# The last expert step and the closing output stage of a gated attention and expert block, run in two column halves

### What is the reference?

```python
def ffn(x, norm_scale, wg, bg, w1, b1, w2, b2):
    xf = x.reshape(-1, shape[-1])
    xn = xf * jax.lax.rsqrt(jnp.mean(xf * xf, axis=-1, keepdims=True) + EPS) * norm_scale
    logits = xn @ wg + bg
    vals, idx = jax.lax.top_k(logits, K)
    gates = jax.nn.softmax(vals, axis=-1)
    gate_full = jnp.einsum('tke,tk->te', jax.nn.one_hot(idx, E, dtype=gates.dtype), gates)
    h = jnp.einsum('th,ehd->etd', xn, w1) + b1[:, None, :]
    a = jnp.minimum(h[..., ::2], LIMIT)
    b = jnp.clip(h[..., 1::2], -LIMIT, LIMIT)
    s = a * jax.nn.sigmoid(ALPHA * a) * (b + 1.0)
    y = jnp.einsum('eti,eih->eth', s, w2) + b2[:, None, :]
    t = jnp.einsum('eth,te->th', y, gate_full)
    return x + t.reshape(shape)
...
x = x + jnp.tanh(g_xattn[0]) * attention(ctx_2048, _layernorm(x, axis=-1), L0_xattn_b, itok_Bx1_68_817)
x = x + jnp.tanh(g_ffn[0]) * ffn(_layernorm(x, axis=-1), ...)
```

### What does the change do?

In step 63 (the last) VectorE writes `hid` in two halves of 256 columns and ScalarE `hidh` in two; GpSimd makes the low part of the first half, VectorE that of the second. The last down product is made by halves, three matmuls of 256 columns each. The closing copy, transposes, scale-and-add and store are made by halves too, and the transposes go to two other PSUM banks instead of into the bank they come from. The last down product signals once, after both halves. The other groups are as they were, and so is the other work.

```diff
--- before.py
+++ after.py
@@ -44,6 +44,8 @@
 GATES_BY_PE = 8
 GATE_SLOTS = 8
 RING = 3
+LAST_STEP = E * G - 1
+HALF = N // 2
 CLIPS_BY_ACT = (1, 4, 6, 9, 12, 14)
 EARLY_BATCHES = B - GROUP
 
@@ -201,7 +203,7 @@
 
         ysb_ready, oT_done, outb_ready, stored = sems("ysb_ready oT_done outb_ready stored")
 
-        gate_rows_ready, gates_stored, b1top_ready, clip_step = sems("gate_rows_ready gates_stored b1top_ready clip_step")
+        gate_rows_ready, gates_stored, b1top_ready, clip_step, hidl_last_ready = sems("gate_rows_ready gates_stored b1top_ready clip_step hidl_last_ready")
         gate_in = [sem(f"gate_in{slot}") for slot in range(GATE_SLOTS)]
 
         block = stack.enter_context(nc.Block())
@@ -332,9 +334,13 @@
                 load_gate(k)
                 if k >= 2 * E and k % E == E - 1:
                     store_out(k // E - 2)
-            for n in (G - 2, G - 1):
-                store_out(n)
-            sp.wait_ge(stored, 16 * G)
+            store_out(G - 2)
+            for j in range(2):
+                sp.wait_ge(outb_ready, G + j)
+                first = (G - 1) * GROUP + j * (GROUP // 2)
+                sp.dma_start(out_rows[:, bass.ds(first, GROUP // 2), :],
+                             outb[:, first * D:(first + GROUP // 2) * D].rearrange("p (b d) -> p b d", d=D)).then_inc(stored, 16)
+            sp.wait_ge(stored, 16 * (G + 1))
 
 
         @block.gpsimd
@@ -437,7 +443,8 @@
 
                     k = E * n + e
                     pool.wait_ge(hidh_ready, k + 1)
-                    nc.gpsimd.tensor_tensor(hidl[e % HID_SLOTS][:, :], hid[k % RING][:, :], hidh[e % HID_SLOTS][:, :],
+                    c = slice(0, HALF if k == LAST_STEP else N)
+                    nc.gpsimd.tensor_tensor(hidl[e % HID_SLOTS][:, c], hid[k % RING][:, c], hidh[e % HID_SLOTS][:, c],
                                             ALU.subtract).then_inc(hidl_ready, 1)
                     if first and e + EARLY_EXPERTS < E:
                         expert_lo(e + EARLY_EXPERTS)
@@ -632,8 +639,16 @@
                         expert_hi(e + EARLY_EXPERTS)
 
             def tail(n):
-                hidden_hi(n, E - 1)
-                collect(n)
+                e = E - 1
+                act.wait_ge(down_done, LAST_STEP + 1 - HID_SLOTS)
+                for j in range(2):
+                    act.wait_ge(hid_ready, LAST_STEP + 1 + j)
+                    nc.scalar.activation(hidh[e % HID_SLOTS][:, at(j, HALF)], hid[LAST_STEP % RING][:, at(j, HALF)],
+                                         ACT.Copy).then_inc(hidh_ready, 1)
+                act.wait_ge(down_done, LAST_STEP + 1)
+                act.wait_ge(oT_done, n)
+                for j in range(2):
+                    nc.scalar.activation(ysb[:, at(j, HALF)], p_y[n % 2][:, at(j, HALF)], ACT.Copy).then_inc(ysb_ready, 1)
 
             act.wait_ge(b1_ready, 1)
             act.wait_ge(b1top_ready, 1)
@@ -927,6 +942,11 @@
                         dve.wait_ge(lin_ready, k + 1)
                         nc.vector.scalar_tensor_tensor(hid[k % RING][:, :], p_hb(k)[:, :], W_SCALE * (1.0 - LIMIT),
                                                        gated[par][:, :], ALU.add, ALU.mult).then_inc(hid_ready, 1)
+                    elif k == LAST_STEP:
+                        for j in range(2):
+                            nc.vector.scalar_tensor_tensor(hid[k % RING][:, at(j, HALF)], p_hb(k)[:, at(j, HALF)],
+                                                           W_SCALE * (1.0 + LIMIT), gated[par][:, at(j, HALF)],
+                                                           ALU.min, ALU.mult).then_inc(hid_ready, 1)
                     else:
                         nc.vector.scalar_tensor_tensor(hid[k % RING][:, :], p_hb(k)[:, :], W_SCALE * (1.0 + LIMIT),
                                                        gated[par][:, :], ALU.min, ALU.mult).then_inc(hid_ready, 1)
@@ -937,8 +957,19 @@
                     if first and e == LAST_GATES + 1:
                         evacuate_gates(2)
 
+            def tail(n):
+                c, slot = at(1, HALF), (E - 1) % HID_SLOTS
+                dve.wait_ge(hidh_ready, LAST_STEP + 2)
+                nc.vector.tensor_tensor(hidl[slot][:, c], hid[LAST_STEP % RING][:, c], hidh[slot][:, c],
+                                        ALU.subtract).then_inc(hidl_last_ready, 1)
+                for j in range(2):
+                    dve.wait_ge(oT_done, G + j)
+                    c = slice(n * N + j * HALF, n * N + (j + 1) * HALF)
+                    nc.vector.scalar_tensor_tensor(outb[:, c], (p_y[(n + 1) % 2], bank[0])[j][:, 0:HALF], out_scale[:, 0:1],
+                                                   res[:, c], ALU.mult, ALU.add).then_inc(outb_ready, 1)
+
             dve.wait_ge(res_ready, B)
-            run_groups(dve, group, finish)
+            run_groups(dve, group, tail)
 
 
         @block.tensor
@@ -1166,10 +1197,27 @@
                     elif not first:
                         down(n - 1, E + e - LAG)
 
+            def last_down(n):
+                e, slot = E - 1, (E - 1) % HID_SLOTS
+                w = slice(e * D, (e + 1) * D)
+                for j in range(2):
+                    c = at(j, HALF)
+                    pe.wait_ge((hidl_ready, hidl_last_ready)[j], (LAST_STEP + 1, 1)[j])
+                    last = product(p_y[n % 2][:, c], w2h[:, w], w2l[:, w], hidh[slot][:, c], hidl[slot][:, c], False, j == 1)
+                last.then_inc(down_done, 1)
+
             def tail(n):
-                for e in range(E - LAG, E):
+                for e in range(E - LAG, E - 1):
                     down(n, e)
-                tokens_out(n)
+                last_down(n)
+                pe.wait_ge(outb_ready, n)
+                pe.wait_ge(gated_ready, LAST_STEP + 1)
+                for j in range(2):
+                    pe.wait_ge(ysb_ready, G + j)
+                    for c in range(GROUP // 2):
+                        last = nc.tensor.transpose((p_y[(n + 1) % 2], bank[0])[j][:, c * S:(c + 1) * S],
+                                                   ysb[:, at(j * (GROUP // 2) + c, S)], idf[:, :])
+                    last.then_inc(oT_done, 1)
 
             pe.wait_ge(b2_ready, 1)
             run_groups(pe, group, tail)
```

### What does the profiler show before the change?

One profiled execution on the slowest core, in us unless ns is written; L12 is line 12 of the kernel. 1 busy time (PEld: TensorE's weight loads), 2 busy tenths in 40 slices (PEclk: granted clock), 3 DMA queues, 4 the chain that ended last, 5 costly groups with the idle time before them and its releaser, 6 DMA issues.

```text
span 274.0 us, 5936 instructions
## 1 busy us (share of the span) xinstructions
PE 233.7 (85%) x2009; PEld 119.3 (44%) x2009; DVE 228.8 (83%) x571; ACT 204.5 (75%) x417; POOL 147.4 (54%) x247
## 2 busy tenths in 40 slices
PE   0569888889999887564799999999999999999982
PEld 0335555555555554353234433344444444444430
DVE  4865999999999988285899999979988898988971
ACT  3535888888888885444898975888888789878870
POOL 2952455555666553336177676646655665655561
PEclk9999999999999997555799999999999999999999
DMA  3557900000000000000079373444453464753201
GB/s 68 170 145 218 321 13 4 2 4 0 2 2 2 5 2 0 2 1 1 14 120 148 52 147 120 150 141 111 139 139 135 108 167 140 150 121 132 62 0 38
DMA packets 19021, 22.59 MB, mean 82 GB/s; under 512 B 2816, under 2 KB 11312, under 8 KB 18992
## 3 DMA queue, kind: packets, MB, share of 16 engines
q1 hardware_dynamic: 18416, 22.21, 31.4%
q10 hardware_dynamic: 576, 0.01, 0.1%
HBM read 21.03 MB, written 1.18 MB: 81 GB/s over the span
## 4 chain that ended last, share of the span: by engine, by line
PE 41%; DVE 40%; issue 8%; POOL 6%; ACT 3%; DMA 1%; POOLq 0%; DVEq 0%; ACTq 0%
DVE bank L696 11%; PE bank L1103 10%; PE bank L1105 10%; PE bank L1104 10%; DVE bank L911 4%; DVE q2T L738 2%; PE bank L978 2%; DVE xn L681 2%; DVE x1s L723 2%; POOL hidl L440 2%; DVE bank L715 2%; DVE gated L916 2%; PE bank L1004 2%; POOL sel L410 1%; DVE gated L921 1%
## 5 line engine op out<-in xcount | busy, mean ns | idle before, releaser
L440 POOL TENSOR_TENSOR hidl<-hid,hidh 128x512 f16<-128x512 f32 x64 | 73.4, 1159 | 54.5 <-ACT hidh L587 54.5
L1103 PE MATMUL bank<-xh,w1h 128*128 128x512 f16 x128 | 49.2, 384 | 1.9 <-DVE hid L931 1.9
L587 ACT ACTIVATE hidh<-hid 128x512 f16<-128x512 f32 x64 | 40.1, 626 | 13.9 <-DVE hid L931 13.5
L1104 PE MATMUL bank<-xh,w1l 128*128 128x512 f16 x128 | 49.0, 383 | 0.0
L1105 PE MATMUL bank<-xl,w1h 128*128 128x512 f16 x128 | 49.0, 383 | 0.0
L485 ACT ACTIVATE prob<-bank 128x512 f32<-128x512 f32 x64 | 38.3, 598 | 12.8 <-PE bank L989 12.6
L696 DVE TENSOR_REDUCE bank<-bank 128x4 f32<-128x512 f32 x64 | 42.5, 684 | 3.3 <-PE bank L968 3.3
L620 ACT ACTIVATE bank<-bank,b1a 128x512 f32<-128x512 f32 x56 | 36.6, 654 | 8.3 <-PE bank L1105 7.9
L921 DVE SCALAR_TENSOR_TENSOR gated<-bank,call 128x512 f32<-128x512 f32 x56 | 38.1, 680 | 1.4 <-ACT bank L620 1.4
L911 DVE TENSOR_SCALAR bank<-bank,b1b 128x512 f32<-128x512 f32 x46 | 34.4, 749 | 0.0
L931 DVE SCALAR_TENSOR_TENSOR hid<-bank,gated 128x512 f32<-128x512 f32 x46 | 31.8, 691 | 1.6
(11 more groups left out here) (136 smaller groups left out, 438.4 us busy)
## 6 DMA issues: line engine op xcount, KB each, us to landing
call<-gates_dram SPq DMA_DIRECT2D x56, 256.0 KB, 3.4
call<-in_ctx_dram SPq DMA_DIRECT2D x16, 128.0 KB, 2.2
w1f<-in_L_ffn_w_dram SPq DMA_DIRECT2D x1, 2048.0 KB, 9.8
xall<-in_x_dram SPq DMA_DIRECT2D x16, 64.0 KB, 2.1
out_dram<-outb SPq DMA_DIRECT2D x4, 256.0 KB, 3.6
gates_dram<-gate_rows SPq DMA_DIRECT2D x16, 8.0 KB, 1.4
b2r<-in_L_ffn_b_dram SPq DMA_DIRECT2D x2, 8.0 KB, 2.9
len_i<-in_itok_Bx_dram ACTq DMA_DIRECT2D x1, 8.0 KB, 3.1
```

The source lines that it names most:

```text
L440: nc.gpsimd.tensor_tensor(hidl[e % HID_SLOTS][:, :], hid[k % RING][:, :], hidh[e % HID_SLOTS][:, :], ALU.subtract).then_inc(hidl_ready, 1)
L587: nc.scalar.activation(hidh[e % HID_SLOTS][:, :], hid[k % RING][:, :], ACT.Copy).then_inc(hidh_ready, 1)
L1103: nc.tensor.matmul(dst, wh, ah, start=start, stop=False)
L1104: nc.tensor.matmul(dst, wl, ah, start=False, stop=False)
```

### How fast was the old version?

| What | Before |
|---|---|
| Median of 3 runs | 275.95 us |
| Lowest and highest run | 273.73 and 275.98 us |
| The profiled execution | 275.82 us, span 274.0 us |
| TensorE busy (matmul) | 233.7 us, 85% of the span |
| VectorE busy | 228.8 us, 83% |
| ScalarE busy | 204.5 us, 75% |
| GpSimd busy | 147.4 us, 54% |

### Did it help?

The edit saved 0.71% of the run time.

| What | Before | After |
|---|---|---|
| Median of 17 runs | 275.85 us | 272.63 us |
| Lowest and highest run | 273.73 and 277.94 us | 272.30 and 276.80 us |
| Ratio after to before, 95% interval | | 0.9929, 0.9902 to 0.9956 |
| The profiled execution | 275.82 us, span 274.0 us | 274.29 us, span 272.5 us |
| From the start of the last gated product to the end of the span | 8.30 us | 6.88 us |

The runs of each kernel do not scatter evenly: they fall on levels some 2.1 us apart. Six of the 17 runs before lie at 273.73 to 273.92 and ten at 275.73 to 276.07; after, ten lie at 272.30 to 272.77 and six at 274.24 to 274.49; one run of each kernel lies higher. Each ratio in this document leaves out the runs that are more than 1.5% above the fastest of their kernel, here the one higher run of each. Both profiled executions belong to the middle level, so their traces can be laid side by side.

The account below looks back on a forecast made before the run. The prediction took the kernel's end as a pure chain of engines waiting on each other: 1.1 us earlier through the additions plus 0.3 us in the last store, about 1.4 us off 275.95, gave 274.5 us, between 272.4 and 276.1.

Parts of the forecast that it names:

- The size of the sum: Whole end chain in halves: about 1.4 us off 275.95 us, half a per cent.
- 1.1 ahead of the store: Chain from last gated product through closing additions: VectorE ends at 270.20 instead of 271.29, 1.1 us earlier.
- 0.3 in it: Last store: moves 128 KB instead of 256 KB, with the first under way since 269.7; 0.3 us off.
- The last down product: Last expert step on TensorE: six matmuls at half the 0.21 us spacing, from 267.44 to about 268.27.
- the way through the second: Second half in the last expert step: product ends at 266.63, cast at 267.08, VectorE's low half at 267.54.
- The two products: Last gated product on VectorE: some 0.47 us per 256-column half, halves ending at 266.17 and 266.63.
- The two casts: ScalarE casts in the last step: about 0.40 to 0.42 us per half, ending at 266.62 and 267.08.
- the two closing copies: Closing copy on ScalarE: about 0.40 to 0.42 us per half, ending at 268.71 and 269.13.
- VectorE's subtraction of 256 columns: Low part of the second half in the last step: about 0.42 us on VectorE, ending at 267.54.
- The rival that would have ended slower: Chain end: second store queues behind first, doubled fixed costs and semaphore hops take back the overlap; 276.6 us.

### Why the prediction held, and what in it was off

**Main cause.** The kernel ends in a chain in which each engine waits for the one ahead of it, with nothing else left to do. The change cuts each link in two, so the next engine starts after the first half. From the start of the last gated product (`hid` of the last step, on VectorE) to the end of the span the kernel before took 8.30 us and the changed one 6.88 us, 1.42 us less, and the work ahead of it started 0.08 us apart in the two traces. With the halves in the expert step alone this stretch took 7.46 us, with those in the closing part (copy, transposes, addition, store) alone 7.72 us: 0.84 and 0.58 us, which add up to the 1.42; each of these gains is good to about 0.1 us.

**The size of the sum was right.** The prediction put the gain at 1.4 us: 1.1 ahead of the store and 0.3 in it. The traces show 1.11 (0.89 up to the last down product, 0.22 from there to the store) and 0.31. The run times agree once it is known that the runs of one kernel fall on levels some 2.1 us apart: the medians of the lower levels are 273.82 and 272.41 us, 1.41 apart, those of the middle levels 275.93 and 274.43 us, 1.50 apart.

**The last down product.** It was predicted that its matmuls run from 267.44 to 268.27; they ran from 267.37 to 268.21. Counted from the start of the gated product that is 1.74 to 2.57 us forecast and 1.75 to 2.59 measured. The way through the first half came out as forecast, but the way through the second, which was off the critical path, had two terms wrong, of opposite sign:
- Halves that follow each other on one engine cost less than two separate instructions. The two products were put at 0.93 us together and took 0.76: each took 0.42, and the second began 0.08 us before the first had ended. The two casts were therefore done 1.24 us after the start of the product, not 1.38. It was the same in the two closing copies, which took 0.66 us together where 0.82 was put; the first, which alone is on the critical path, took 0.39 where 0.40 was put.
- VectorE's subtraction of 256 columns was put at 0.42 us and took 0.69. It ran beside GpSimd's subtraction (266.64 to 267.31) and ended 0.28 us after it, at 267.59. That is 1.97 us after the start of the product, where 1.84 was forecast. The Trainium skill, "SBUF — State Buffer", section "Who interferes with whom", says that a VectorE instruction with both inputs in SBUF contends with a GpSimd instruction that reads SBUF, and that the one that issued later is held until the other is done; the trace agrees in so far as GpSimd's half, which issued first, kept its 0.67 us and VectorE's took about 0.27 longer than estimated. But it ended only 0.28 us after GpSimd's, less than the 0.42 estimated for the whole of it, so not all of it can have waited. No run here measured that subtraction with GpSimd idle, and no row that the prediction names shows the 0.42: it is an estimate, which fits the 0.36 us that a two-input VectorE instruction of 192 columns took in the kernel before. It cost nothing: TensorE was issuing the three matmuls of the first half, 0.11 us apart, and the next was due at 267.70, later than 267.59.

**The help of the second engine was worth it all the same.** With both low halves made on GpSimd, one after the other, the second group of matmuls started 0.62 us behind the first instead of 0.33, and the end stretch was 7.15 us instead of 6.88.

**The rival that would have ended slower** had the second store queue behind the first and the doubled fixed costs eat the overlap. With one store of 256 KB in place of the two, the time from issue to the end was 2.67 us instead of 2.37. A store of 256 KB landed 2.3 us after its issue, and each of the two of 128 KB 1.9 us. The two stores are worth about 0.3 us, and the second took no longer than the first.

**The time itself: the step that was off is the one from the gain to the median.** The prediction took 1.4 us off the 275.95 us of three runs, gave 274.5 us, and treated the spread of 273.73 to 275.98 as noise around it. The measured median is 272.63 us, 1.9 us lower and only 0.23 us above the lower end of the range, 272.4. The spread is not noise around one value: runs of one kernel sit on levels some 2.1 us apart, and the median is on whichever holds more than half of them. Before, six of 17 runs were on the lower level, after, ten of 17. The median therefore moved by one level (2.1 us) on top of the gain. The measured ratio, 0.9929 of 275.85 us or 1.96 us, is the gain of 1.4 to 1.5 us and the shift of runs between levels: leaving out the one higher run of each kernel, the lower share rose from 6/16 to 10/16, and a quarter of 2.1 us is 0.53. The prediction has no term for that shift; that the median stayed inside the range in spite of it is in part luck. Nothing in the traces ties the shift to the change: in the profiled executions most of the difference is there before 33 us, where the same 512-column matmul of TensorE took 0.63 us in one execution and 0.38 us in another, while the change acts from 265 us on. But it is not shown to be chance either. Over all runs on record the kernel before lay on its lowest level in 10 of 36, and the changed kernel and its four variants in 24 of 45. Whether the changed program has a part in that stays open. With the expert step alone in halves the ratio was 0.9902, lower than that of the whole change, with an end stretch 0.58 us longer; this also says that the ratios carry shares of levels that weigh more than the parts compared.

The Trainium skill, "TensorE: Matmul & The Clock Gate", section "What you observe", says for back-to-back matmuls that the moment at which TensorE goes over to its faster rate varies from run to run, by 0.5 us either way. The two durations, read where the work is the same up to there, agree that it varies, but by more: it came at about 22.6 us in one execution and at about 27 us in another.

### What carries over to other kernels?

Where a kernel ends (or a stage drains) in a chain of single instructions on different engines, cutting each link in two takes off what the next one can overlap, here 1.4 of 8.3 us for 13 more instructions (5949 against 5936); size a half from a row of its own length, and count two halves in a row on one engine as less than two alone. Give the last store its own early half when half the bytes land measurably sooner. When repeated runs of one kernel fall on levels, compare level with level or a stretch inside the trace, since a median may jump a whole level for reasons that lie elsewhere.

### What did the runs show of the hardware that was not expected?

- Executions with the same work differed by some 2 us, and with that by how late TensorE's matmuls went over from 0.63 to 0.38 us for 512 columns near the start: at about 22.6 us in one, at 27.3 to 28.3 us in four, at 31.8 us in one. That the one makes the other is likely, but not shown by a run.
- A VectorE subtraction of 256 columns with both inputs in SBUF took 0.69 us beside one of GpSimd, while GpSimd's took 0.67 us both beside it and, with both halves on GpSimd, without it.
- Two instructions of 256 columns in a row took 0.76 us on VectorE where each took 0.42, and 0.66 us on ScalarE where each took 0.38: the second began 0.08 and 0.10 us before the first had ended.
